# A graph layer with segment maximum: the iota row of the selecting matrix in PSUM, and two pairs of PSUM banks made single

### Which function is being tuned?

```python
h = relu(layernorm(x))
feat = concat([h[dst], h[src] - h[dst]])
m = relu(feat @ W1 + b1) @ W2 + b2
out = x + segment_max(m, dst)        # 0 where a node has no edge
```

### Which lines change?

The iota row of 42 elements is copied once from SBUF to a PSUM bank, and the comparison that makes L reads it there. To make a bank free, `messages` has one PSUM bank in place of two, and so has the transposed scan; their two waits for a free bank ask for one group later.

```diff
-        A_ps, M_ps, ST_ps, sel_ps = bank[0:2], bank[2:4], bank[4:6], bank[6:8]
+        A_ps, M_ps, ST_ps, sel_ps = bank[0:2], bank[2], bank[3], bank[6:8]
+
+        iota_free_ps = bank[4][:, 0:WN]
...
-                act.activation(ST[:, g % 2, :, 0:F], ST_ps[g % 2][:, :].rearrange("p (t f) -> p t f", f=F),
+                act.activation(ST[:, g % 2, :, 0:F], ST_ps[:, :].rearrange("p (t f) -> p t f", f=F),
                                ACT.Copy).then_inc(S_["st_evac"], 1)
...
             def messages(g):
                 pe.wait_ge(S_["h_done"], g + 1)
-                wait(pe, "scan_done", g - 1)
-                pe.matmul(M_ps[g % 2][:, :], w2_sb[:, :], H[:, g % 2, :], start=True, stop=True).then_inc(S_["m_done"], 1)
+                wait(pe, "scan_done", g)
+                pe.matmul(M_ps[:, :], w2_sb[:, :], H[:, g % 2, :], start=True, stop=True).then_inc(S_["m_done"], 1)
...
                 pe.wait_ge(S_["scan_done"], g + 1)
-                wait(pe, "st_evac", g - 1)
+                wait(pe, "st_evac", g)
                 for t in range(GT):
-                    i = pe.transpose(ST_ps[g % 2][:, t * P:(t + 1) * P], S[:, g % 2, t * P:(t + 1) * P], ident[:, :])
+                    i = pe.transpose(ST_ps[:, t * P:(t + 1) * P], S[:, g % 2, t * P:(t + 1) * P], ident[:, :])
...
+            dve.tensor_copy(iota_free_ps, iota_free1[:, :]).then_inc(S_["dve_init"], 1)
+            dve.wait_ge(S_["dve_init"], 7)
...
                 dve.tensor_tensor(L[:, g % 2, :, :],
-                                  iota_free1[:, :].rearrange("p (o w) -> p o w", o=1).to_broadcast([P, GT, WN]),
+                                  iota_free_ps.rearrange("p (o w) -> p o w", o=1).to_broadcast([P, GT, WN]),
                                   rel_last_col[:, r, m:m + GT].rearrange("p (t o) -> p t o", o=1).to_broadcast([P, GT, WN]),
                                   ALU.is_equal).then_inc(S_["L_done"], 1)
...
-                dve.tensor_tensor_scan(S[:, k, :], rowbuf[:, g % AHEAD, 1, :], M_ps[k][:, :], initial, ALU.add, ALU.max
+                dve.tensor_tensor_scan(S[:, k, :], rowbuf[:, g % AHEAD, 1, :], M_ps[:, :], initial, ALU.add, ALU.max
                                        ).then_inc(S_["scan_done"], 1)
```

### What did one profiled run look like?

The page is one execution under the profiler, slowest core; times in us unless marked ns, Lnnn a source line. Parts: engine busy times, 40 slices in busy tenths (PEclk is TensorE's granted clock), DMA queues, the critical chain, the costliest instruction groups (busy, mean ns, idle before and its releaser), DMA issues.

```text
span 1034.8 us, 18102 instructions
## 1 busy us (share of the span) xinstructions
PE 835.5 (81%) x4860; PEld 549.6 (53%) x4860; DVE 525.6 (51%) x1278; ACT 312.2 (30%) x528; POOL 749.7 (72%) x791
## 2 busy tenths in 40 slices
PE   4564588888888888888888888888787888777886
PEld 3554355555555555555555555555455555544553
DVE  5585355555555555455555555554444544444453
ACT  4674122222222222222222222222222222222222
POOL 6517777777777777777777777777777777777773
PEclk9898799999999999999999999999999999999999
DMA  9727644444444444444444444444444444444431
GB/s 220 246 64 224 180 125 130 133 126 126 132 130 128 126 129 129 123 128 130 129 126 128 130 125 129 128 132 119 118 124 113 131 117 121 120 126 116 117 89 35
DMA packets 109176, 134.52 MB, mean 130 GB/s; under 512 B 50265, under 2 KB 67491, under 8 KB 108885
## 3 DMA queue, kind: packets, MB, share of 16 engines
q1 hardware_dynamic: 71642, 73.96, 25.1%
q0 software_dynamic: 25024, 51.30, 18.3%
q10 hardware_dynamic: 12408, 8.09, 2.7%
HBM read 120.63 MB, written 15.82 MB: 132 GB/s over the span
## 4 chain that ended last, share of the span: by engine, by line
PE 26%; POOL 24%; DMA 17%; ACT 13%; issue 13%; ACTq 4%; DVE 2%; SPq 1%; POOLq 0%; DVEq 0%
POOL G L304 24%; PE bank L612 13%; PE bank L632 12%; DMA out_dram<-res 11%; ACT ST L522 6%; ACT H L516 5%; ACTq L526 2%; DMA G<-q_table,idx_all 2%; ACTq L529 2%; DMA p_planes<-p_part 1%; DMA q_table<-q_rows 1%; PE bank L558 1%; DMA x_sb<-in_x_dram 1%; PE bank L568 1%; DMA p_win<-p_planes 1%
## 5 line engine op out<-in xcount | busy, mean ns | idle before, releaser
L304 POOL DMA_INDIRECT G<-q_table,idx_all x752 | 720.0, 957 | 256.3 <-issue 251.7
L777 DVE TENSOR_TENSOR_SCAN S<-rowbuf,S,bank 128x512 f32<-128x512 bf16 x195 | 249.6, 1280 | 438.0 <-PE bank L618 438.0
L632 PEld LDWEIGHTS bank<-ST,L 128*42 128x42 f32 x1568 | 160.6, 117 | 244.8 <-ACT ST L522 244.8
L516 ACT ACTIVATE H<-bank,b_col 128x512 f32<-128x512 f32 x196 | 134.7, 687 | 490.8 <-PE bank L612 490.8
L632 PE MATMUL bank<-ST,L 128*42 128x129 f32 x1568 | 212.1, 277 | 82.8 <-ACT ST L522 82.8
L612 PE MATMUL bank<-ident,G 128*128 128x128 f32 x1564 | 228.3, 289 | 29.4 <-DMA G<-q_table,idx_all 29.1
L618 PE MATMUL bank<-H,w_sb 128*128 128x512 f32 x392 | 221.6, 647 | 24.3 <-ACT H L516 0.8
L612 PEld LDWEIGHTS bank<-ident,G 128*128 128x128 f32 x1564 | 191.2, 192 | 71.0 <-DMA G<-q_table,idx_all 41.9
L522 ACT ACTIVATE ST<-bank 128x512 f32<-128x512 f32 x196 | 117.0, 597 | 187.3 <-DMA out_dram<-res 167.0
L624 PE MATMUL bank<-ident,S 128*128 128x128 f32 x784 | 118.6, 274 | 0.4 <-DVE S L777 0.4
L618 PEld LDWEIGHTS bank<-H,w_sb 128*128 128x128 f32 x392 | 59.1, 189 | 100.0 <-ACT H L516 98.9
(11 more groups left out here) (72 smaller groups left out, 206.5 us busy)
## 6 DMA issues: line engine op xcount, KB each, us to landing
rowbuf<-rows_dram SPq DMA_DIRECT2D x196, 256.0 KB
G<-q_table,idx_all POOLq DMA_INDIRECT x752
p_win<-p_planes SPq DMA_DIRECT2D x196, 31.5 KB
out_dram<-res ACTq DMA_DIRECT2D x196, 21.0 KB
x_win<-in_x_dram SPq DMA_DIRECT2D x195, 21.0 KB
p_planes<-p_part SPq DMA_DIRECT2D x12, 336.0 KB
out_dram<-in_x_dram ACTq DMA_DIRECT2D x1, 3125.0 KB, 12.8
q_table<-q_rows SPq DMA_DIRECT2D x12, 224.0 KB
```

What stands on the lines that cost most here:

```text
L304: pool.indirect_dma_start(G[:, c, t, :], None, q_table[:, :], idx_of(g * GT + t)).then_inc(signal, 16)
L516: act.activation(H[:, g % 2, :], A_ps[g % 2][:, :], ACT.Relu, bias=b1_col[:, :]).then_inc(S_["h_done"], 1)
L632: i = pe.matmul(sel_ps[g % 2][0:WN, 0:F + 1], L[:, g % 2, t, :], ST[:, g % 2, t, :], start=(t == 0), stop=(t == GT - 1))
L777: dve.tensor_tensor_scan(S[:, k, :], rowbuf[:, g % AHEAD, 1, :], M_ps[k][:, :], initial, ALU.add, ALU.max).then_inc(S_["scan_done"], 1)
```

### How long did it take before?

| what | value |
|---|---|
| median of 3 runs | 1038.36 us (1038.04 to 1039.6) |
| the profiled execution | 1036.62 us |
| its span | 1034.8 us |
| mean granted TensorE clock | 0.979 of full speed |
| TensorE busy | 835.5 us (81%) |
| GpSimd busy | 749.7 us (72%) |
| VectorE busy | 525.6 us (51%) |
| ScalarE busy | 312.2 us (30%) |

### Faster or slower?

Faster: a run takes 0.82% less time than it did.

The kernel with the change takes 1030.4 us (median of 4 runs, 1029.92 to 1030.9) against 1038.96 us (4 runs, 1038.04 to 1039.6) of the kernel before on the same chip: a ratio of 0.9918, 95% interval 0.9901 to 0.9935, or 8.6 us less.

A forecast was written before the change was run, and what follows sets the result against it. The prediction took GpSimd's back-to-back gathers to bound the kernel. Free waits, a comparison 0.06 us longer within VectorE's idle time and a one-time copy summed to nothing on the path: 1038.3 us, range 1036.0 to 1040.4 us.

The forecast's parts named there:

- the gathers set the end: GpSimd's 752 indirect gathers run back to back, 957 ns each and about 0.30 us between two; TensorE waits for them.
- the new waits for the single banks cost nothing: On TensorE, the two later waits for a free bank should be free, since earlier instructions there already wait for the same.
- the comparison would take 60 ns longer from PSUM: VectorE's comparison that makes L: 318 + 60 = about 380 ns, the extra vanishing in 2.06 us idle before each scan.
- The sum is nothing on the path: Waits, longer comparison and one-time iota copy together add nothing to the time the gathers set: 1038.3 us.
- the way to a faster end: Rival: the SBUF operand causes a third of the gathers' 13 ns excess over 0.94 us, so 3 us go; chance 0.13.

### Why was the prediction wrong?

**The main cause.** VectorE's comparison that makes L held back GpSimd's gathers while both its operands came from SBUF, and no longer does with one of them in PSUM. With the two single banks alone and the row back in SBUF the kernel took 1038.05 us (ratio to before 0.9995, 0.9986 to 1.0005); with the row in PSUM as well 1030.4 us (0.9918, 0.9901 to 0.9935). In the profiles the 752 gathers went from 720.0 to 713.5 us, with a median of 944 ns in both. Behind the first 110 us of the kernel before, 52 of the 56 gathers of over 974 ns (the long ones) ended about 0.82 us behind the end of a comparison (8.0 us over the median in sum); after the change none did. The Trainium skill, page "SBUF — State Buffer", section "Who interferes with whom", says that a VectorE instruction with two SBUF inputs contends with a GpSimd instruction that reads SBUF, and that one with at most one SBUF input, outside the two-port modes, doesn't. The gathers read their row numbers (`idx_all`) from SBUF, and for the comparison this trace agrees: 944 ns in place of some 1,100 ns for a gather that starts just behind it.

**That the gathers set the end: right.** The gathers run back to back in both kernels, the last one was issued 5.86 us earlier after the change, and the span is 5.8 us shorter.

**That the new waits for the single banks cost nothing: right.** The order on TensorE already contained them; with the banks alone the kernel took 1038.05 us, a ratio to before of 0.9986 to 1.0005.

**That the comparison would take 60 ns longer from PSUM: wrong, and harmless.** It took 317 ns in place of 318. The 60 ns were taken from two instructions of different kinds (343 ns with a PSUM operand, 283 ns without); the second of them, given a PSUM operand in one of the experiments, took 282 ns. Two kinds of instruction don't price an operand.

**"The sum is nothing on the path": the step that failed.** The prediction put the change at nothing and expected 1038.3 us; the kernel took 1030.4 us, 8.6 us less than before. VectorE has about 2 us of idle time per group, and the prediction took its work as free for that reason. But the comparison reached the bounding engine without any semaphore between them. The prediction had seen the trace of this, a mean gather of 957 ns over a usual 0.94 us, and named the mechanism as the way to a faster end. It guessed that a third of this excess was the comparison's and expected 3 us from it, with a chance of 0.13 for a faster end. So the hold was left out of the sum and mis-sized as a rival: over all 752 gathers the trace before has 10.1 us above 944 ns each, and 6.5 us of it went. Which VectorE instruction stands beside each long gather shows it in the trace before: for 52 of 56 it is this comparison.

**What the place of the comparison is worth.** Left in SBUF but made to wait for the end of the instruction before it (the sum that adds x), it cost about half: 1033.73 us against 1037.78 us of the kernel before beside it. Moved behind the scan the kernel took 1034.67 us. With one more instruction between sum and comparison (and the single banks) it took 1045.13 us when that instruction read PSUM and 1043.2 us when it read SBUF. So the price of such an instruction is not its length alone. That the hold begins ahead of the comparison's recorded start behind the sum is shown (a comparison that started 0.18 us behind a gather held it for 0.37 us); by what mechanism is open.

### What carries over to other kernels?

When GpSimd's DMA issues bound a kernel, a VectorE instruction with idle time around it can still be on the path: look for the issues that are longer than the median, and see which VectorE instruction stands beside them. Moving one operand of that instruction to a spare PSUM bank took the hold away here at no cost in its own time (317 against 318 ns), and a wait that keeps it from following another instruction directly gave about half of the gain (4 of 8.6 us). Then keep apart what a part of the change does: the two banks given up for it cost nothing, since an earlier wait on the same engine already covered theirs.

### What did the runs show of the hardware that was not expected?

- The comparison's hold on a gather fixes its own rhythm: a meeting every 8.9 us, two groups, since the hold of 0.16 us equals what seven gathers (8.74 us) lack to two groups. So gathers met the comparison several times in a row, each time equally soon behind its start.
- Whoever comes first keeps the other waiting: beside gathers of 0.94 us the comparison, made to wait for the instruction before it, took 0.41 in place of 0.33 us. The gather does so only around its start: a comparison that began 0.04 us behind a gather's start took its usual 0.33 us.
- The sum into `res` (it adds x, directly before the comparison), with both operands in SBUF, stands beside only 2 of the 22 long gathers of the trace after, and with the comparison left in SBUF, moving one operand of the sum to PSUM changed nothing (ratio 1.0002, 0.9991 to 1.0013). It does hold a gather that meets it: in the trace after five gathers began 0.08 to 0.15 us behind its start, and all ended 0.82 us behind its end, 0.16 us over the usual in sum. So what two operands in SBUF cost goes by how many gathers begin beside them. The longest of the five:

```profile
414.71 0.28 DVE L792 TENSOR_TENSOR res<-t_win,x_win 42x128 f32<-42x128 f32 x1
414.80 1.02 POOL L306 DMA_INDIRECT G<-q_table,idx_all  x1 [0.30 <-issue]
```

- The instruction that makes the one-hot matrix of the target rows meets gathers too: 20 of the 22 long gathers left after the change go with it, and its mean rose from 343 to 363 ns, so it is also held itself. In the trace after, 43 of its 196 began 0.49 to 0.72 us behind a gather's start; all ended 1.06 us behind that start and took up to 0.57 us, where an undisturbed one takes 0.33 us.
